# Repeated table matmuls ahead of the expert tiles, with the shift, the set-up and the first load moved

**Profiler page.** How to read it: one execution, slowest core, us unless ns; L and a number is a source line. 1 busy time by engine, 2 the same in 40 slices (tenths; PEclk the granted TensorE clock), 3 DMA queues, 4 the chain that set the end, 5 groups by cost and what they waited for, 6 DMA issues and landing times.

```text
span 234.4 us, 3706 instructions
## 1 busy us (share of the span) xinstructions
PE 176.5 (75%) x824; PEld 124.3 (53%) x825; DVE 171.0 (73%) x511; ACT 104.1 (44%) x271; POOL 146.1 (62%) x144
## 2 busy tenths in 40 slices
PE   0224888697969789840308999999999999999930
PEld 0212346566665565730205777777777776776720
DVE  0589889999999999779943676766677665865630
ACT  2563877958769676233502333333323333232200
POOL 1085397695959695204446377777777777777550
PEclk9999999977967997755555999999999999999985
DMA  6469185776977356214013133333323233333200
GB/s 199 142 235 325 37 299 173 254 230 238 281 250 253 117 183 184 93 44 145 3 36 103 47 97 109 93 100 94 107 91 112 73 114 91 112 79 99 70 11 0
DMA packets 20679, 31.19 MB, mean 133 GB/s; under 512 B 2510, under 2 KB 14294, under 8 KB 20664
## 3 DMA queue, kind: packets, MB, share of 16 engines
q1 hardware_dynamic: 16472, 21.27, 27.3%
q0 software_dynamic: 3744, 9.51, 13.8%
q10 hardware_dynamic: 448, 0.23, 0.5%
HBM read 22.45 MB, written 9.47 MB: 136 GB/s over the span
## 4 chain that ended last, share of the span: by engine, by line
DVE 33%; PE 23%; issue 16%; POOL 12%; DMA 6%; ACT 5%; POOLq 1%; DVEq 1%; ACTq 0%
PE bank L765 11%; POOL shared L436 7%; DVE sv L874 6%; PE bank L785 6%; DVE six L854 5%; DMA shared<-x_rows,get_id 4%; DVE sk L874 4%; POOL out L442 4%; DVE yt L884 3%; DVE six L913 3%; PE bank L741 2%; DMA shared<-x 2%; DVE at_lo L1006 2%; ACT eb L508 2%; DVE nmr L865 2%
## 5 line engine op out<-in xcount | busy, mean ns | idle before, releaser
L765 PE MATMUL bank<-wgu,ngt 128*128 x156 | 54.3, 471 | 0.1
L442 POOL DMA_INDIRECT out<-ob,put_id x39 | 39.7, 1018 | 18.2 <-issue 11.7
L436 POOL DMA_INDIRECT shared<-x_rows,get_id x39 | 38.1, 977 | 17.9 <-issue 9.8
L785 PE MATMUL bank<-wdn,hht 88*128 x156 | 40.1, 380 | 0.0
L613 ACT ACTIVATE ngt<-bank 128x256 f32<-128x256 f32 x39 | 15.0, 384 | 41.5 <-PE bank L741 41.5
L1032 DVE TENSOR_SCALAR ng<-shared 128x256 f32 (+1 forms) x39 | 19.0, 488 | 19.7 <-DMA shared<-x_rows,get_id 19.1
L765 PEld LDWEIGHTS bank<-wgu,ngt 128*128 128x128 f32 x156 | 27.1, 193 | 9.6 <-issue 1.5
L691 PE MATMUL bank<-kc,shared 128*128 128x128 f32 x64 | 13.1, 371 | 22.2 <-ACT shared L543 22.2
L383 POOL TENSOR_TENSOR x2t<-yt,shared 128x512 f32<-128x512 f32 x15 | 18.8, 1272 | 16.0 <-DVE yt L884 16.0
L785 PEld LDWEIGHTS bank<-wdn,hht 88*128 88x128 f32 x156 | 26.5, 190 | 2.4 <-issue 0.2
L620 ACT ACTIVATE sg<-bank 128x176 f32<-128x176 f32 x39 | 12.4, 317 | 34.3 <-PE bank L765 34.3
(11 more groups left out here) (102 smaller groups left out, 298.0 us busy)
## 6 DMA issues: line engine op xcount, KB each, us to landing
x_rows<-row SPq DMA_DIRECT2D x8, 532.0 KB, 3.8
shared<-x SPq DMA_DIRECT2D x8, 512.0 KB, 4.0
shared<-ctx_t SPq DMA_DIRECT2D x8, 512.0 KB, 6.0
shared<-x_t SPq DMA_DIRECT2D x8, 512.0 KB, 4.0
wgu<-gate_up_t SPq DMA_DIRECT2D x8, 352.0 KB, 6.0
wdn<-down_t SPq DMA_DIRECT2D x8, 176.0 KB
shared<-x_rows,get_id POOLq DMA_INDIRECT x39, 2.8
out<-ob,put_id POOLq DMA_INDIRECT x39, 2.5
```

Source lines behind the costliest of these rows:

```text
L436: pool.indirect_dma_start(out=xg[:, n, :], out_offset=None, in_=scratch, in_offset=bass.IndirectOffsetOnAxis(ap=get_id[:, n:n + 1], axis=0 ...
L442: pool.indirect_dma_start(out=out, out_offset=bass.IndirectOffsetOnAxis(ap=put_id[:, n:n + 1], axis=0), in_=ob[n % 4][:, :], in_offset=Non ...
L765: last = nc.tensor.matmul(gu_ps[k % 2][:, 0:2 * I], ngt[k][:, g, :], wgu_flat[:, g, bass.ds(at, 2 * I)], start=(g == 0), stop=(g == G - 1))
L785: last = nc.tensor.matmul(o_ps[k % 2][:, 0:C], hht[k][:, a, :], wdn_flat[:, a, bass.ds(at, C)], start=(a == 0), stop=(a == 1))
```

**Timings so far.**

| what | value |
|---|---|
| time, median of three | 236.6 us (236.25 to 237.54) |
| the profiled execution | 236.46 us, span 234.4 us |
| busy: TensorE, VectorE, ScalarE, GpSimd | 176.5, 171.0, 104.1, 146.1 us |
| VectorE's statistics of a new block begin (steps 3 to 7) | 30.48, 39.58, 50.01, 60.42, 70.83 us |
| granted TensorE clock, 60 to 93, 98 to 120 and 136 to 225 us | 0.84, 0.50, 1.00 of full speed |
| TensorE in a step at its faster pace: read-out, logits, row transposes of one half | 0.85 x 4, 1.70, 0.63 us |
| last of the 32 list matmuls ends | 117.8 us |
| first gather issued; its rows normalised | 119.6; 122.6 to 123.1 us |

**Reference program.**

```
# x, ctx: 64 x 64 x 256 float32 (4096 tokens of 256 channels)
def wkv_step(carry, kv):            # over the 64 tokens of a sequence
    p, q, o = carry; kt, vt = kv
    no = max(o, u + kt); A = exp(o - no); E = exp(u + kt - no)
    y = (A * p + E * vt) / (A * q + E)
    no2 = max(w + o, kt); A2 = exp(w + o - no2); E2 = exp(kt - no2)
    return (A2 * p + E2 * vt, A2 * q + E2, no2), y
x = x + wkv(w, u, layernorm(x), ctx)
n = layernorm(x)
logits = n @ router_w.T             # 8 experts
expert, weight = argmax, softmax over the two best logits [0]
x = x + weight * down[expert](silu(gate[expert](n)) * up[expert](n))   # 176 hidden
```

**Modification.** TensorE repeats the multiplication by the table of ones 22 times after the list matmuls, into a bank that nobody reads. The first block's rows are loaded in four parts with a semaphore each, and the constants are loaded after w and u. The set-up of u, the decay, the tables and the router moves ahead of step 1. From step 3 on, VectorE's shift1 comes after the first scan, and ScalarE's normalise after both evacuations; TensorE does both halves of rows before to_channels. The search for the best expert is cut as 28 and 4 token groups instead of 24 and 8, and both parts stand after the steps. The second half of the last block's statistics comes after the slots.

```diff
+WARM = 22
...
+            def load_first_rows():
+                for j in range(JT):
+                    sp.dma_start(xr[0][:, j, :], x_v[:, 0, j]).then_inc(x0_in[j], 16)
...
-            load_rows((0, 0))
+            load_first_rows()
...
-            act.dma_start(kc[:, :], consts).then_inc(const_in, 16)
             act.dma_start(wu[:, 0, :], w).then_inc(wu_in, 16)
             act.dma_start(wu[:, 1, :], u).then_inc(wu_in, 16)
+            act.dma_start(kc[:, :], consts).then_inc(const_in, 16)
...
-                if active(s, 0):
+                if active(s, 0) and s < 3:
                     normalise(t)
...
                 if active(s, 3):
                     evacuate(before3, 1)
+                if active(s, 0) and s >= 3:
+                    normalise(t)
...
+            exp_wu()
             act.wait_ge(const_in, 16)
             ln1((0, 0))
             get_rstd1((0, 0))
             normalise((0, 0))
-            exp_wu()
...
                     rows(back(t, 3, 2), 0)
+                    rows(back(t, 3, 2), 1)
                 if active(s, 0):
                     to_channels(t)
-                if active(s, 3):
-                    rows(back(t, 3, 2), 1)
...
             last.then_inc(id_ready, 1)
+            for n in range(WARM):
+                nc.tensor.matmul(bank[7][:, 0:E * NT], one_b[:, :], hot[:, :, :].rearrange("p e i -> p (e i)"),
+                                 start=True, stop=True)
             pe.wait_ge(word_ready, 1)
...
                 for j in range(JT):
+                    if t == (0, 0):
+                        wait(dve, x0_in[j], 16)
                     last = vec.bn_stats(six1[h][:, j, :], xr[h][:, j, :])
...
-                if active(s, 0):
+                if active(s, 0) and s < 3:
                     shift1(t)
-                if s == BLOCKS + 1:
-                    for h in range(2):
-                        dve.wait_ge(logit_read[h], BLOCKS // 2 - 1)
-                    first_best(0, NT - 2 * JT)
                 if active(s, 1):
                     scan(back(t, 1, 2), sk, ek, ek_ready, sk_ready)
+                if active(s, 0) and s >= 3:
+                    shift1(t)
...
+            setup_bonus()
             stats1((0, 0))
+            setup_tables()
             shift1((0, 0))
-            setup_bonus()
             setup_decay()
+            setup_router()
             dve.wait_ge(decay_ready, 1)
-            run_blocks(step, 1, 2)
-            setup_router()
-            run_blocks(step, 2, 3)
+            run_blocks(step, 1, 3)
             keep_router()
             run_blocks(step, 3, BLOCKS + 2)
...
             keep_logits(late)
+            dve.wait_ge(logit_read[0], BLOCKS // 2)
+            dve.wait_ge(logit_read[1], BLOCKS // 2 - 1)
+            first_best(0, NT - JT)
             stats2(late)
             keep_logits(final)
-            dve.wait_ge(logit_read[0], BLOCKS // 2)
             dve.wait_ge(logit_read[1], BLOCKS // 2)
-            first_best(NT - 2 * JT, NT)
-            stats2(final)
+            first_best(NT - JT, NT)
+            stats2_half(final, 0)
...
                                      op0=ALU.mult, op1=ALU.add).then_inc(lo_ready, 1)
+            stats2_half(final, 1)
+            stats2_join(final)
```

More of the change, by code:

```diff
@@ L214, in build @@
         x_in, xt_in, v_in, rows_out = (sems(n, 2) for n in ("x_in", "xt_in", "v_in", "rows_out"))
+        x0_in = sems("x0_in", JT)
         six1_ready, mv1_ready, lnv1_ready, rstd1_ready, nmr1_ready, xn_ready = (sems(n, 2) for n in (
@@ L398, in normalise_last @@
                 i, h = t
-                wait(pool, x_in[h], 16 * (i + 1))
+                wait(pool, x_in[h], 16 * (i + h))
                 wait(pool, nmr1_ready[h], i + 1)
@@ L538, in normalise @@
                 i, h = t
-                wait(act, x_in[h], 16 * (i + 1))
+                wait(act, x_in[h], 16 * (i + h))
                 wait(act, nmr1_ready[h], i + 1)
@@ L828, in setup_decay, with setup_tables @@
                 last.then_inc(decay_ready, 1)
+            def setup_tables():
+                dve.wait_ge(const_in, 16)
+                vec.tensor_copy(order_b[:, :], kc[:, K_ORDER:K_ORDER + P])
+                vec.tensor_copy(iota_b[:, :], kc[:, K_IOTA:K_IOTA + P])
+                vec.tensor_copy(tile_b[:, :], kc[:, K_TILE:K_TILE + NT])
             def setup_router():
@@ L838, in setup_router @@
                 vec.tensor_scalar_mul(rmean[:, :], rsum[:, :], 1.0 / C).then_inc(setup_v, 1)
-                vec.tensor_copy(order_b[:, :], kc[:, K_ORDER:K_ORDER + P])
-                vec.tensor_copy(iota_b[:, :], kc[:, K_IOTA:K_IOTA + P])
-                vec.tensor_copy(tile_b[:, :], kc[:, K_TILE:K_TILE + NT])
                 dve.wait_ge(setup_v, 4)
@@ L850, in stats1 @@
                 i, h = t
-                wait(dve, x_in[h], 16 * (i + 1))
+                wait(dve, x_in[h], 16 * (i + h))
                 wait(dve, xn_ready[h], 2 * i)
                 for j in range(JT):
+                    if t == (0, 0):
+                        wait(dve, x0_in[j], 16)
                     last = vec.bn_stats(six1[h][:, j, :], xr[h][:, j, :])
@@ L905, in keep_logits, with stats2_half, stats2_join @@
                 last.then_inc(logit_read[h], 1)
-            def stats2(t):
+            def stats2_half(t, q):
                 i, h = t
-                for j in range(JT):
-                    if j % 2 == 0:
-                        wait(dve, rows_read[h], 2 * i + j // 2 + 1)
+                wait(dve, rows_read[h], 2 * i + q + 1)
+                for j in (2 * q, 2 * q + 1):
                     last = vec.bn_stats(six2[h][:, j, :], row[h][:, j, 0:C])
                 last.then_inc(six2_ready[h], 1)
-                wait_apart(dve, six2_ready[h], i + 1)
+            def stats2_join(t):
+                i, h = t
+                wait_apart(dve, six2_ready[h], 2 * i + 2)
                 for j in range(JT):
@@ L918, in stats2 @@
                 last.then_inc(mv2_ready[h], 1)
+            def stats2(t):
+                stats2_half(t, 0)
+                stats2_half(t, 1)
+                stats2_join(t)
             done = [0]
```

**Effect.** Run time went up by 2.3%.

The changed kernel takes 242.4 us (median of four, 241.22 to 244.02) against 237.0 us (four runs, 236.25 to 237.54): ratio 1.0234, 95% interval 1.0157 to 1.031. It is slower, clear of the noise, though the interval leaves open whether by more than 2%; 233.0 us had been forecast. The profiled execution took 241.22 us. One execution further down, of the kernel without the repeated matmuls (245.8 us), was in a slow state and stands in no ratio.

A forecast was written before the change was run, and what follows sets the result against it. VectorE, nearly always busy, was to bound the block steps, and GpSimd's gathers and scatters the expert tiles. Terms -3, +2, -1 and two thirds of -2 make about -3.5: 233.0 us, range 229.0 to 236.5.

The forecast's parts named there:

- The closed chain: Block steps: with normalise behind both evacuations TensorE's loop closes at 10.5 to 11.4 us against 10.4; +0 to +4, likely +2.
- the term for the slow clock: Block-step loop: channel transposes taken as 1.1 us fast or 1.97 slow, with the read-out at 3.4 us.
- The shift behind the scan: Block steps: VectorE's shift no longer waits for GpSimd, 0.90 us instead of 0.16, five times, at most -3.7 us.
- The start: First half: router set-up moved into the first steps' wait, about 2.6 us, and the split load, about 0.5 us: -3.
- The repeated matmuls: Before the first expert tile: 22 matmuls keep the clock up, tile 0 and later scatters about 2 us sooner; two chances in three.
- The drain: After the steps: best-expert work leaves the last division's path and half of the last statistics moves behind the slots: -1 us.
- The other side: New loop at half clock throughout (12 us a step, +7), clock falling before the first rows: 239 us; slower 0.11.

**Why the prediction was wrong.**

**The main cause.** The change is slower because normalise, put behind both evacuations on ScalarE, and both row transposes, put ahead of the channel transposes on TensorE, make TensorE wait for its own earlier work through ScalarE in every step, and about half of that price is the clock that falls in these waits. With normalise and the row transposes alone put back the kernel took 227.7 us instead of 242.4, so this order costs 14.7 us. With the order kept and TensorE's waits filled with unread matmuls it took 234.7 us, so at least 7.7 us of it come from the clock. The rest is the chain's length at full clock and step 3, the first step in the new order.

**The closed chain was seen, and mis-sized.** The prediction added up the chain (read-out, logits, two row transposes with two evacuations, normalise, channel transposes) to 10.5 to 11.4 us a step against VectorE's 10.4, and gave it +2 us in all. At full speed that sum held: with the waits filled the step took 10.55 us, some 0.3 us of it the filler's own. As changed it took 12.6 us on average over four steps. The failed step is the term for the slow clock in this sum: it counted only the channel transposes as slow (1.97 us for 1.09) and took the read-out behind them at 3.4 us. The read-out starts at half clock too and took 5.0, 5.5, 4.0 and 4.9 us in the four steps. So the four steps took 50.4 us where they had taken 40.3, 2.5 us more each and not up to 1 us. Step 3, for which the sum had no term, lost another 2.7 us: 12.8 us in all, where +2 was forecast. The Trainium skill, TensorE: Matmul & The Clock Gate, section "HAM oscillation", describes a loop that falls to the slow clock in each round's wait for a transfer and pays the transition each time. The trace agrees, with a wait for ScalarE in the transfer's place: in the five steps to which the new order applies, the channel transposes behind the wait of 2.2 us took 1.97 us each.

The trace of the kernel before could have warned of this. Its channel transposes were slow too, from 56.70 and from 67.11 us, and TensorE's timeline goes on behind them with

```profile
58.47 1.06 PE L669 MATMUL bank<-kc,x2t 128*128 128x128 f32 x4
59.36 1.22 PE L679 MATMUL bank<-ev,diag 128*128 128x512 f32 x2
...
69.77 2.08 PE L679 MATMUL bank<-ev,diag 128*128 128x512 f32 x2
71.64 1.80 PE L680 MATMUL bank<-sv,kc 128*128 128x504 f32 x2
```

The second row transposes (1.06 us instead of 0.63) took up much of the slow time there, before the read-out began, and one read-out was slow even so. The change moved these row transposes ahead, so the read-out came first behind the slow channel transposes, and the chain that now sets the step goes through both.

**What the order costs was not in the sum.** The prediction let the chain cancel the 0.75 us a step that the late shift saves. For the time of the changed kernel that is right, but it hides the price. What the chain must be compared with is the step that VectorE could have had: with the shift late and the other two engines in the old order it was 9.64 us. Whatever the chain exceeds that by is lost: 0.9 us a step at full clock, 3.0 us with the clock falling.

**The shift behind the scan: right.** Where VectorE's late shift was kept and the other engines' order put back, it took 0.14 us instead of 0.90 in four of its five steps (0.75 in the first), and the kernel took 227.7 us instead of 231.2 with the whole order put back: 3.5 us, near the 3.7 that was called the most it could give. In the kernel before, the shift began at 53.86 us and ended with GpSimd's multiplication (52.23 to 54.74 us); behind the scan GpSimd is idle (48.30 to 49.65 us, with the shift at 49.35). The Trainium skill, SBUF — State Buffer, section "Who interferes with whom", says that a VectorE instruction with two inputs in SBUF, the on-chip memory, contends with a GpSimd instruction that reads SBUF, and that the port pair which the two share is an exclusive lock; the trace agrees, with 0.90 us beside GpSimd's work and 0.14 without.

**The start: right.** Forecast 3 us. VectorE began step 3 4.9 us sooner in the changed kernel (25.46 instead of 30.40 us), and 3.1 us sooner (27.33 us) in the profiled execution of the kernel with the step order put back, where the first rows landed later; so the forecast lies at the lower end of what the runs show. The set-up moved off VectorE's path, and it shrank as well: the diag took 0.46 us instead of 2.00. What the load in four parts gave by itself was not tried.

**The repeated matmuls: no gain.** With two chances in three they were to keep the clock up for the first tile and give 2 us. Without them the kernel took 241.7 us, with them 242.4, the same within the intervals, and the first gate and up matmuls took 2.71 us as before. The step that failed is the one from "fills a wait" to "keeps the clock up". The repeats end at 126.2 us, the granted clock is 1.00 until 127.5, while TensorE idles, and 0.50 from 129.4 on, when the first tile needs it. The first tile's rows come 5 us after the list, one by one, and the short transposes between them leave TensorE idle half of the time (0.96 us busy of 1.90).

**The drain: right, and too small.** Forecast 1 us. From the last channel transposes to the end of the list it took 36.7 us instead of 40.2. With the step order put back and the rest of the change kept it was 37.5 us; with the new step order alone in the kernel before, 38.8. So the drain's own change (the search for the best expert off the path of the last division, half of the last statistics behind the slots) won 2.1 to 2.7 us; which of the two gave more was not tried.

**The other side had been named, by its time.** "The new loop at half clock throughout, 12 us a step, 239 us" came near the 242.4 us, but partly by luck: the loop was not at half clock throughout, for in the step from 47.6 to 60.9 us the logits (1.68 us) and the first row transposes (0.51 us) ran at their fast rate. The sum behind it is loose as well: 1.6 us in each of four steps is 6.4 us and not 7, and the forecast's own terms add up to -3.3 us and not -3.5; neither changes the outcome. The chance given to a slower kernel, 0.11, went with a sum in which only the channel transposes could be slow.

**What to carry to other kernels.**

When a call is moved within one engine's program, write down the cycle it closes with the other engines' programs, and compare its length with the step that the busiest engine could have, not with the step it has now. A wait in such a cycle that TensorE sits out can have a second price, the slow matmuls behind it, so the cycle is to be added up with the read-out and whatever else follows the wait at the slow rate. Filler matmuls helped here where they ran up to the work that needed the clock: inside the steps they gave 7.7 us, ahead of rows that came in one by one nothing. Even so the filled kernel (234.7 us) stays 7.0 us behind the one that leaves ScalarE and TensorE in their old order (227.7 us).

**What the runs showed of the hardware beyond that.**

- In the changed kernel TensorE's second row transposes, behind a wait of 0.7 us, still ran at the fast rate (0.66 us); in the wait of 2.2 us that followed the clock fell, with the channel transposes at 1.97 us instead of 1.09 and a read-out up to 5.5 us instead of 3.4.
- The clock that the repeats had raised was up in an idle stretch (1.00 from 126.2 to 127.5 us) and down in the dense one that followed (0.50 from 129.4 to 132.2 us): here it went by what TensorE had done before, so the level read in a stretch says little of that stretch's own work.
- The two multiplications that write the diag took 2.00 us beside GpSimd's multiplications (18.49 to 20.98 us) and 0.46 us where GpSimd was idle: in a place where the other engine is quiet the operation itself became shorter.
